# GpSimd's scaling of the last head between its two causal masks

## The chip, the cores and the metric

The program runs on one core of one Trainium2 chip. Its engines are TensorE (PE in the profile, its weight loads PEld), VectorE (DVE), ScalarE (ACT), GpSimd (POOL) and SyncE (SP), which issues all transfers. Each engine works through its own list of instructions in order; they wait for each other by semaphores. The metric is the device time of one execution in microseconds.

## What is computed

A layer norm, then attention and a small feed-forward net on the same normed input, both added to the input. There are 32 batches of 256 tokens with 128 features, 16 heads of width 64 and 4 key heads. Each token and head chooses two of four nodes; a node's positions count only its own members, so a rotary embedding is applied once per node. Cut to what matters:

```python
tk_vals, tk_idx = top_k(logits, 2); tk_w = softmax(tk_vals)
pos = cumsum(member) - member                    # position within the node
for n in range(4):
    qr, kr = rotate(q, pos[..., n]), rotate(k, pos[..., n])
    scores = where(causal & member[..., n], qr @ kr.T * SCALE, -1e9)
    outs.append(softmax(scores) @ v)
y = sum over the two chosen nodes of tk_w * outs
x + y @ wo + ffn(xn)
```

## The kernel before

Of the four nodes only the two chosen ones are computed for each token: "slot" 0 and slot 1. The 256 tokens are two blocks of 128 rows. For the first block only its own 128 keys can be seen ("near" scores, the diagonal block of both), for the second block 256 keys ("far": all scores of the second block). A head's scores stand in `merged`, 768 columns: 0 to 255 near, 256 to 767 far, in each half slot 0 and then slot 1.

All engines run the same loop over batches b, and in it over heads k from 0 to 15; one pass is called step k here. Two batches make one iteration of a hardware loop (14 iterations, so 13 jumps back; batch 0 and the last three stand outside). A head's work is spread over several steps:

- Step k: TensorE makes the far and the near scores (`scores_far` L425, `scores_near` L435). ScalarE copies half of each out of PSUM (`later`, L618, L624), VectorE takes the maximum of the two members (`merge_far` L851, `merge_near` L858), GpSimd puts the causal mask on the diagonal parts (`causal` L1041, first far, then near).
- Step k+1: VectorE takes the row maxima (`largest` L865, far, then near), ScalarE the exponentials of slot 0 into `exp0` (SBUF) and of slot 1 into `p_exp` (PSUM). VectorE inverts the sum of slot 0 (`invert0` L873), GpSimd multiplies slot 0 by it and by the slot's weight (`scale` L1051: one instruction of 128 columns, one of 256, into `scaled`).
- Step k+2: VectorE inverts and weighs slot 1 (L879, L884) and adds both slots to `probs` (`combine` L893, L894). Later TensorE transposes them (L443) and multiplies by the values (L454).

VectorE's order in step k is: far and near maximum of k-1, inverse, weight and `probs` of k-2, far merge of k, first place for other work, inverse of slot 0 of k-1 (L873), second place for other work, near merge of k, and in even steps the rotary product of a query pair (L840). The other work is mostly the routing of a coming batch. Stages of it stand, by a table, at the first and second place of steps 15, 0, 1, 2, 3 and 5:

```python
AFTER = {NH - 1: ((0,), (1, 2))}
NEXT = {0: ((3,), (4,)), 1: ((5, 6), (7, 8)), 2: ((14,), (15,)), 3: ((9,), (10,)), 5: ((11,), (12, 13))}
```

The stages used below: 1 and 2 (`win`, L778 to L785, additions and subtractions of small SBUF tensors), 3 (`mem`, L788, four comparisons with a number), 4 (a cast L791, a copy L792, two small operations L793, L794), 5 and 6 (L796, L798), 7 (two products L800, L801), 12 and 13 (L811, and `wslot` L814), and 14 (L817, L818), after which TensorE can transpose the codes of the next batch (L376). In steps 5 to 8 the second place also holds `fractions` (L832), which TensorE's L394 waits for.

GpSimd's order in step k is: in even steps the rotary product of a key pair (`multiply_k`, L1022), in odd steps the two sums that finish a pair (`add_rotated`, L1032); then the far and the near mask of head k; then `scale` of head k-1.

Of the kernel before, what the change touches and what calls it, by code (L numbers as in the profile page):

```python
# [7 lines left out]
NH, NKV, D, ND = 16, 4, 64, 4  # L8
# [40 lines left out]
def routed_attention_block(nc, x, wq, wk, wv, wr, wo, Win, bin_, W1, b1, W2, b2, Wout, bout, consts, out):  # L49
# [4 lines left out]
    with ctx:  # L54
# [137 lines left out]
        def wait(eng, s, value):  # L192

            if not (isinstance(value, int) and value <= 0):
                eng.wait_ge(s, value)
# [8 lines left out]
        def body(eng, steps, prologue):  # L204

            prologue()
            steps(0, 0, True, True)
            with eng.Fori(0, (B - 4) // 2) as i:
                steps(i * 2 + 1, 1, True, True)
                steps(i * 2 + 2, 0, True, True)  # L210
            steps(B - 3, 1, True, True)
            steps(B - 2, 0, True, False)
            steps(B - 1, 1, False, False)

        def lagged(b, k, lag):

            g = k - lag
            if g < 0:
                return b - 1, g + NH, not first(b)
            return b, g, g < NH  # L220

        def placed(b, hp):

            return qk_in[hp % 4], 64 * (b * 2 + hp // 4 + 1)

        def rotated(b, k, more):

            hp = k // 2 + 2
            return ((b, hp),) if hp < HP else ((b + 1, hp - HP),) if more else ()
# [782 lines left out]
        @block.gpsimd  # L1012
        def _(pool):
            tt, ts = nc.gpsimd.tensor_tensor, nc.gpsimd.tensor_scalar

            def multiply_k(b, hp):

                H, kv = b * HP + hp, hp // 2
                pool.wait_ge(k_kept, b * NKV + kv + 1)
                pool.wait_ge(pair_cs_in[hp % 2], 64 * (b * (HP // 2) + hp // 2 + 1))  # L1020
                wait(pool, rot_made, 2 * H)
                tt(prod_k[:, :, :].rearrange("p c (s i) -> p c s i", s=2),  # L1022
                   k_sb[:, kv % 2].rearrange("p c (o i) -> p c o i", o=1).broadcast_to([128, 2, 2, N]),
                   pair_cs[:, hp % 2].rearrange("p c (s i) -> p c s i", s=2), ALU.mult).then_inc(k_prod, 1)

            def add_rotated(b, hp, what):
                H, r = b * HP + hp, hp % 2
                landed, value = placed(b, hp - 2)
                wait(pool, landed, value)
                pool.wait_ge((q_prod, k_prod)[what], H + 1)  # L1030
                parts = (prod_q[:, r], prod_k)[what]
                tt(rot[:, r, what], parts[:, 0], parts[:, 1], ALU.add).then_inc(rot_made, 1)  # L1032

            def causal(b, g, far):

                G, r = b * NH + g, g % 2
                pool.wait_ge((near_merged, far_merged)[far], G + 1)
                pool.sem_inc(pool_waited, 1)
                rows = merged[:, r, 256:768] if far else merged[:, r, 0:256]
                at = rows.rearrange("p (s j) -> p s j", s=2)[:, :, 128 * far:128 * far + 128]  # L1040
                nc.gpsimd.affine_select(out=at, in_=at, pattern=[[0, 2], [-1, 128]], compare_op=ALU.is_ge, fill=low_fill, base=0,  # L1041
                                        channel_multiplier=1).then_inc((near_masked, far_masked)[far], 1)

            def scale(b, g, par):

                G, r = b * NH + g, g % 2
                pool.wait_ge(recip0_made, G + 1)
                wait(pool, probs_made, G - 1)
                pool.sem_inc(pool_waited, 1)
                for n, cols in ((0, slice(0, 128)), (1, slice(128, 384))):  # L1050
                    ts(scaled[:, r, cols], exp0[:, r, cols], recip0[:, r, n:n + 1], wslot[:, par, n, g, 0:1], ALU.mult, ALU.mult).then_inc(scaled_made, 1)  # L1051

            def prologue():
                nc.gpsimd.memset(qk[:, :, :, :, :], 0.0).then_inc(zeroed, 1)
                pool.wait_ge(weights_in, 16 * WEIGHT_LOADS)
                halves = lambda t: t.rearrange("p (h c f) -> p h c f", c=2, f=F)
                q_from, q_to = halves(wq_sb[:, :]), halves(wq_rot[:, :])
                ts(q_to[:, :, 0], q_from[:, :, 1], -SCALE, None, ALU.mult).then_inc(weights_made, 1)
                ts(q_to[:, :, 1], q_from[:, :, 0], SCALE, None, ALU.mult).then_inc(weights_made, 1)
                k_from = halves(wk_in)  # L1060
                both = lambda v: v.rearrange("p h (o f) -> p h o f", o=1).broadcast_to([128, NKV, 2, v.shape[-1]])
                nc.gpsimd.tensor_copy(wk_two[:, :, :, :], both(wk_in.rearrange("p (h d) -> p h d", h=NKV))).then_inc(weights_made, 1)
                ts(wk_rot[:, :, :, 0:F], both(k_from[:, :, 1]), -1.0, None, ALU.mult).then_inc(weights_made, 1)
                nc.gpsimd.tensor_copy(wk_rot[:, :, :, F:D], both(k_from[:, :, 0])).then_inc(weights_made, 1)
                pool.wait_ge(weights_made, 5)
                ts(wq_sb[:, :], wq_sb[:, :], SCALE, None, ALU.mult).then_inc(weights_made, 1)
                for hp in range(2):
                    multiply_k(0, hp)
                    add_rotated(0, hp, 0)
                    add_rotated(0, hp, 1)  # L1070

            def steps(b, par, more, more2):
                for k in range(NH + (0 if more else 1)):
                    for rb, hp in rotated(b, k, more) if k < NH else ():
                        if k % 2 == 0:
                            multiply_k(rb, hp)
                        else:
                            add_rotated(rb, hp, 0)
                            add_rotated(rb, hp, 1)
                    if k < NH:  # L1080
                        causal(b, k, 1)
                        causal(b, k, 0)
                    lb, g, earlier = lagged(b, k, 1)
                    if earlier:
                        scale(lb, g, par if k >= 1 else 1 - par)

            low_fill = pool.to_reg(-BIG)
            body(pool, steps, prologue)


# [23 lines left out]
```

## Time and profile before

| what | value |
|---|---|
| median of 3 runs | 2814.24 us (2812.19 to 2814.24) |
| profiled execution | 2813.93 us, its span 2812.1 us |
| TensorE busy | 2512.1 us, 89% |
| VectorE busy | 2224.1 us, 79% |
| ScalarE busy | 2247.6 us, 80% |
| GpSimd busy | 2147.3 us, 76% |
| mean granted TensorE clock | 0.991 of full speed |

The shares are means over the whole span. A batch takes about 85 us and passes through stretches in which another engine sets the pace, so what an instruction costs is read from the timeline of its stretch.

### The profile page before, as it was taken

To read this page: it belongs to the slowest core of one execution; us is meant where nothing else is said; L and a number is where in the kernel's file an instruction comes from. 1 tells how busy PE (TensorE), PEld (TensorE's weight loads), DVE (VectorE), ACT (ScalarE), POOL (GpSimd) and SP (SyncE) were. 2 spreads that over 40 slices of the span, in tenths; PEclk is the share of its full clock that TensorE was granted. 3 is DMA by queue.
4 is the path that set the end of the run, shared out by engine and by line. 5 is a ranking of instruction groups with operands and counts; after the bars stand their busy time and mean duration, and the time that the engine had idled before them with its cause. 6 is when DMAs were issued, how large, how long until landed. Compare 5 with 4: busy or idle time off the path is not lost.

```text
span 2812.1 us, 62777 instructions
## 1 busy us (share of the span) xinstructions
PE 2512.1 (89%) x13410; PEld 1995.4 (71%) x13410; DVE 2224.1 (79%) x6211; ACT 2247.6 (80%) x7011; POOL 2147.3 (76%) x2827
## 2 busy tenths in 40 slices
PE   1899999898998989999899998989989899899998
PEld 0677777677776767777677776777767677677786
DVE  4787778887877878778877788878778787888775
ACT  2688888787887878888788887878878788788886
POOL 2787787787787877777777777777878777778785
PEclk9899999999999999999999999999999999999999
DMA  3544444444444544444444444444445444444442
GB/s 99 121 113 107 108 101 108 114 110 106 105 107 101 118 108 103 112 98 111 115 105 108 100 111 109 109 108 105 109 100 117 110 103 115 94 115 115 111 114 51
DMA packets 160875, 300.49 MB, mean 107 GB/s; under 512 B 29649, under 2 KB 55761, under 8 KB 160433
## 3 DMA queue, kind: packets, MB, share of 16 engines
q1 hardware_dynamic: 160432, 295.74, 45.0%
q8 instruction: 138, 2.26, 0.4%
q14 instruction: 305, 2.49, 0.3%
HBM read 14.61 MB, written 4.19 MB: 7 GB/s over the span
## 4 chain that ended last, share of the span: by engine, by line
PE 41%; DVE 22%; ACT 17%; issue 14%; DVEq 1%; POOL 1%; ACTq 1%; POOLq 0%
PE p_far L425 14%; PE p_near L435 8%; DVE neg_max L865 5%; DVE prod_q L840 3%; PE p_misc L465 3%; PE p_pt L443 3%; ACT cs L605 2%; PE p_qk L406 2%; PE p_y L454 2%; PE p_qk L405 2%; DVE mem L788 2%; DVE probs L894 2%; ACT cs L604 2%; DVE cs L832 2%; DVE merged L851 2%
## 5 line engine op out<-in xcount | busy, mean ns | idle before, releaser
L425 PE MATMUL p_far<-qk 128*128 128x256 f32 x4096 | 992.2, 384 | 44.6 <-DVE merged L851 21.7
L425 PEld LDWEIGHTS p_far<-qk 128*128 128x128 f32 x4096 | 757.2, 191 | 159.8 <-DVE merged L851 33.8
L1041 POOL TENSOR_SCALAR_AFFINE_SELECT merged<-merged 128x256 f32<-128x256 f32 x1024 | 417.1, 409 | 533.3 <-DVE merged L858 349.3
L1022 POOL TENSOR_TENSOR prod_k<-k_sb,pair_cs 128x1024 f32<-128x1024 f32 x256 | 605.0, 2363 | 85.9 <-issue 48.4
L435 PE MATMUL p_near<-qk 128*128 128x256 f32 x2048 | 534.8, 384 | 43.6 <-DVE merged L858 41.6
L865 DVE TENSOR_REDUCE neg_max<-merged 128x2 f32<-128x512 f32 (+1 forms) x1024 | 532.0, 546 | 49.5 <-issue 32.0
L851 DVE TENSOR_TENSOR merged<-p_far,later 128x512 f32<-128x512 f32 x512 | 350.4, 684 | 204.1 <-ACT later L618 158.9
L1051 POOL TENSOR_SCALAR scaled<-exp,recip,wslot 128x128 f32<-128x128 f32 (+1 forms) x1024 | 502.9, 501 | 4.2 <-issue 3.0
L618 ACT ACTIVATE later<-p_far 128x512 f32<-128x512 f32 x512 | 303.6, 593 | 247.5 <-PE p_far L425 208.6
L435 PEld LDWEIGHTS p_near<-qk 128*128 128x128 f32 x2048 | 349.8, 191 | 85.0 <-DVE merged L858 58.3
L637 ACT ACTIVATE exp<-merged,neg_max 128x128 f32<-128x128 f32 x512 | 206.1, 402 | 196.5 <-DVE p_exp L879 173.8
L1032 POOL TENSOR_TENSOR rot<-prod_k 128x512 f32<-128x512 f32 x256 | 326.7, 1276 | 0.0
L840 DVE TENSOR_TENSOR prod_q<-p_qk,pair_cs 128x1024 f32<-128x1024 f32 x256 | 311.6, 1217 | 18.0 <-PE p_qk L406 10.8
L1032 POOL TENSOR_TENSOR rot<-prod_q 128x512 f32<-128x512 f32 x256 | 325.1, 1270 | 0.8 <-DVE prod_q L840 0.7
L893 DVE SCALAR_TENSOR_TENSOR probs<-p_exp,coef,scaled 128x128 f32<-128x128 f32 x512 | 179.8, 351 | 135.5 <-POOL scaled L1051 79.8
L443 PE MATMUL p_pt<-cst,probs 128*128 128x128 f32 x1536 | 252.7, 273 | 22.2 <-ACT probsT L646 19.2
L639 ACT ACTIVATE exp<-merged,neg_max 128x256 f32<-128x256 f32 x512 | 256.7, 501 | 0.0
L443 PEld LDWEIGHTS p_pt<-cst,probs 128*128 128x128 f32 x1536 | 197.7, 141 | 82.4 <-issue 30.8
L646 ACT ACTIVATE probsT<-p_pt 128x384 f32<-128x384 f32 x512 | 247.5, 483 | 1.5 <-PE p_pt L443 1.5
L639 ACT ACTIVATE p_exp<-merged,neg_max 128x256 f32<-128x256 f32 x512 | 243.8, 476 | 0.0
L894 DVE SCALAR_TENSOR_TENSOR probs<-p_exp,coef,scaled 128x256 f32<-128x256 f32 x512 | 243.6, 476 | 0.0
L858 DVE TENSOR_TENSOR merged<-p_near,later 128x256 f32<-128x256 f32 x512 | 213.7, 417 | 25.4 <-ACT later L624 23.1
(135 smaller groups left out, 4184.2 us busy)
## 6 DMA issues: line engine op xcount, KB each, us to landing
pair_cs<-cs SPq DMA_DIRECT2D x1024, 128.0 KB, 3.2
qk<-rot SPq DMA_DIRECT2D x512, 256.0 KB
qk<-code SPq DMA_DIRECT2D x512, 16.0 KB
x_ln<-in_L_attn_x_dram SPq DMA_DIRECT2D x32, 128.0 KB, 4.4
x_out<-in_L_attn_x_dram SPq DMA_DIRECT2D x32, 128.0 KB, 2.3
out_dram<-x_out SPq DMA_DIRECT2D x32, 128.0 KB, 3.4
wq_sb<-in_L_attn_wq_dram SPq DMA_DIRECT2D x1, 512.0 KB, 7.7
wo_sb<-in_L_attn_wo_dram SPq DMA_DIRECT2D x1, 512.0 KB, 5.4
```

What stands on the lines that cost most here:

```text
L425: last = mm(bank[:, 256 * s:256 * s + 256], q[:, 256 * s + 128:256 * s + 256], key[:, slot_t, :], start=True, stop=True)
L435: last = mm(near[:, :, s], q[:, 256 * s:256 * s + 128], key[:, :, 0:128], start=True, stop=True)
L443: last = nc.tensor.transpose(p_pt[:, 128 * j:128 * j + 128], probs[:, g % 2, 128 * j:128 * j + 128], ident)
L618: fn(later[:, g % 2, 256:768], p_far1[:, :], ACT.Copy).then_inc(far_kept, 1)
L639: fn(to[:, 128:384], merged[:, g % 2, 256 + 256 * s:512 + 256 * s], ACT.Exp, bias=neg_max[:, r, 2 + s:3 + s], accum_out=total[:, r, 2 + s: ...
L840: tt(prod_q[:, hp % 2].rearrange("p c (s i) -> p c s i", s=2), p_qk[:, :].rearrange("p (c o i) -> p c o i", c=2, o=1).broadcast_to([128, 2 ...
L851: tt(merged[:, r, 256:768], p_far0[:, :], later[:, g % 2, 256:768], ALU.max).then_inc(far_merged, 1)
L865: nc.vector.tensor_reduce(neg_max[:, r, 2 * far:2 * far + 2], merged[:, g % 2, cols].rearrange("p (s j) -> p s j", s=2), AX.X, ALU.max, ne ...
L1022: tt(prod_k[:, :, :].rearrange("p c (s i) -> p c s i", s=2), k_sb[:, kv % 2].rearrange("p c (o i) -> p c o i", o=1).broadcast_to([128, 2, ...
L1032: tt(rot[:, r, what], parts[:, 0], parts[:, 1], ALU.add).then_inc(rot_made, 1)
L1041: nc.gpsimd.affine_select(out=at, in_=at, pattern=[[0, 2], [-1, 128]], compare_op=ALU.is_ge, fill=low_fill, base=0, channel_multiplier=1). ...
L1051: ts(scaled[:, r, cols], exp0[:, r, cols], recip0[:, r, n:n + 1], wslot[:, par, n, g, 0:1], ALU.mult, ALU.mult).then_inc(scaled_made, 1)
```

## The change

In each of GpSimd's steps the scaling of head k-1 moves from behind both masks of head k to a place between the far and the near mask. The function itself, what it waits for and what it writes stay as they are.

```diff
                     if k < NH:
                         causal(b, k, 1)
-                        causal(b, k, 0)
                     lb, g, earlier = lagged(b, k, 1)
                     if earlier:
                         scale(lb, g, par if k >= 1 else 1 - par)
+                    if k < NH:
+                        causal(b, k, 0)
```

The orders of the other engines are unchanged. On GpSimd the list of an odd step, here step 15 of a batch, was the following. The instruction on 128x2x128 elements is the far mask, the one on 128x256 the near mask, `scaled` the two of `scale`.

```order
L1032 TENSOR_TENSOR rot<-prod_q 128x512
L1032 TENSOR_TENSOR rot<-prod_k 128x512
L1041 AFFINE_SELECT merged<-merged 128x2x128
L1041 AFFINE_SELECT merged<-merged 128x256
L1051 TENSOR_SCALAR scaled<-exp,recip,wslot 128x128
L1051 TENSOR_SCALAR scaled<-exp,recip,wslot 128x256
```

The same step of the changed kernel:

```order
L1032 TENSOR_TENSOR rot<-prod_q 128x512
L1032 TENSOR_TENSOR rot<-prod_k 128x512
L1041 AFFINE_SELECT merged<-merged 128x2x128
L1051 TENSOR_SCALAR scaled<-exp,recip,wslot 128x128
L1051 TENSOR_SCALAR scaled<-exp,recip,wslot 128x256
L1041 AFFINE_SELECT merged<-merged 128x256
```

The two instructions of `scale` have changed places with the near mask, which is now the last of its step. An even step of GpSimd begins with the key product instead of the two sums; before:

```order
L1022 TENSOR_TENSOR prod_k<-k_sb,pair_cs 128x1024
L1041 AFFINE_SELECT merged<-merged 128x2x128
L1041 AFFINE_SELECT merged<-merged 128x256
L1051 TENSOR_SCALAR scaled<-exp,recip,wslot 128x128
L1051 TENSOR_SCALAR scaled<-exp,recip,wslot 128x256
```

And in the changed kernel:

```order
L1022 TENSOR_TENSOR prod_k<-k_sb,pair_cs 128x1024
L1041 AFFINE_SELECT merged<-merged 128x2x128
L1051 TENSOR_SCALAR scaled<-exp,recip,wslot 128x128
L1051 TENSOR_SCALAR scaled<-exp,recip,wslot 128x256
L1041 AFFINE_SELECT merged<-merged 128x256
```

What follows on GpSimd in the next step, the two sums or the key product, now stands behind the near mask instead of behind `scale`.

## Rows read from the trace of the kernel before

**Rows 1.** The page, the chain that ended last, shares by engine.

```profile
PE 41%; DVE 22%; ACT 17%; issue 14%; DVEq 1%; POOL 1%; ACTq 1%; POOLq 0%
```

**Rows 2.** Windows: stretch, its length, busy us of each engine, granted clock, DMA.

```profile
1446.00:1463.00 17.00, 13.97 (x75) 10.62 (x73) 15.69 (x48) 10.84 (x40) 13.74 (x18) 1.00 0.58 137
```

**Rows 3.** Waits: who for whom, us in total, times, longest.

```profile
POOL merged L1041 <- DVE merged L858: 349.3, 477, 1.8
...
DVE probs L893 <- POOL scaled L1051: 79.8, 228, 0.6
...
DVE probs L893 <- DVE coef L884: 44.0, 238, 0.2
```

**Rows 4.** Timeline of GpSimd, steps 15 and 0: start, length, what, [idle before].

```profile
1444.89 0.41 POOL L1041 TENSOR_SCALAR_AFFINE_SELECT merged<-merged 128x256 f32<-128x256 f32 x1 [1.41 <-DVE merged L858]
...
1445.29 0.98 POOL L1051 TENSOR_SCALAR scaled<-exp,recip,wslot 128x128 f32<-128x128 f32 x2
...
1446.24 2.36 POOL L1022 TENSOR_TENSOR prod_k<-k_sb,pair_cs 128x1024 f32<-128x1024 f32 x1
...
1450.31 0.41 POOL L1041 TENSOR_SCALAR_AFFINE_SELECT merged<-merged 128x256 f32<-128x256 f32 x1 [1.35 <-DVE merged L858]
```

**Rows 5.** Timeline of VectorE in the same steps.

```profile
1443.23 0.16 DVE L873 RECIPROCAL recip<-total 128x2 f32<-128x2 f32 x1
...
1443.57 0.22 DVE L780 TENSOR_TENSOR win<-ge 128x64 f32<-128x64 f32 x1
...
1443.83 0.22 DVE L782 TENSOR_TENSOR win<-win,ge 128x32 f32<-128x32 f32 x1
...
1446.41 0.35 DVE L893 SCALAR_TENSOR_TENSOR probs<-p_exp,coef,scaled 128x128 f32<-128x128 f32 x1 [0.38 <-PE p_pt L443]
...
1447.67 1.53 DVE L788 TENSOR_SCALAR mem<-win 128x32 f32<-128x32 f32 x4
...
1449.11 0.15 DVE L873 RECIPROCAL recip<-total 128x2 f32<-128x2 f32 x1
...
1449.38 0.19 DVE L792 COPY slot<-mem 128x32 f32<-128x32 f32 x1
...
1449.60 0.21 DVE L794 TENSOR_TENSOR low<-mem 128x32 f32<-128x32 f32 x1
...
1449.72 0.42 DVE L858 TENSOR_TENSOR merged<-p_near,later 128x256 f32<-128x256 f32 x1
```

**Rows 6.** Groups by line and shape: count, busy us, mean ns, idle before.

```profile
L1051 POOL TENSOR_SCALAR scaled<-exp,recip,wslot 128x256 f32<-128x256 f32 x512 | 283.7, 554 | 0.0
L1051 POOL TENSOR_SCALAR scaled<-exp,recip,wslot 128x128 f32<-128x128 f32 x512 | 229.0, 447 | 4.2 <-issue 3.0 <-DVE recip L873 1.2
```

**Rows 7.** A timeline at another batch's step 0, and the group of L798.

```profile
1362.35 2.35 POOL L1022 TENSOR_TENSOR prod_k<-k_sb,pair_cs 128x1024 f32<-128x1024 f32 x1 [3.80 <-issue]
1362.49 2.76 DVE L788 TENSOR_SCALAR mem<-win 128x32 f32<-128x32 f32 x4
...
L798 DVE TENSOR_TENSOR slot<-mem,slot 128x128 f32<-128x128 f32 x32 | 14.5, 452 | 1.1
```

**Rows 8.** Timeline of VectorE and TensorE in step 1.

```profile
1455.03 0.28 DVE L801 TENSOR_TENSOR sel<-slot,lg 128x128 f32<-128x128 f32 x1
...
1456.15 1.13 PE L435 MATMUL p_near<-qk 128*128 128x256 f32 x4 [0.57 <-DVE merged L858]
```

**Rows 9.** Timeline of GpSimd, VectorE and TensorE in step 5.

```profile
1473.45 0.41 POOL L1041 TENSOR_SCALAR_AFFINE_SELECT merged<-merged 128x256 f32<-128x256 f32 x1 [0.22 <-DVE merged L851]
...
1473.83 0.22 DVE L814 TENSOR_TENSOR wslot<-se,ssum 128x64 f32<-128x64 f32 x1
...
1474.76 0.39 PE L394 MATMUL p_misc<-posT,freq_bf 96*128 96x256 bf16 x2 [1.61 <-DVE cs L832]
```

**Rows 10.** Timeline of GpSimd and VectorE in steps 3 and 4.

```profile
1465.09 0.41 POOL L1041 TENSOR_SCALAR_AFFINE_SELECT merged<-merged 128x256 f32<-128x256 f32 x1 [0.23 <-DVE merged L858]
...
1466.61 0.35 DVE L893 SCALAR_TENSOR_TENSOR probs<-p_exp,coef,scaled 128x128 f32<-128x128 f32 x1 [0.39 <-POOL scaled L1051]
...
1468.80 0.42 DVE L858 TENSOR_TENSOR merged<-p_near,later 128x256 f32<-128x256 f32 x1 [0.44 <-ACT later L624]
```

## The prediction

> **What bounds the kernel now.** I read the chain that ended last first. By engine it is 41% TensorE, 22% VectorE, 17% ScalarE and only 1% GpSimd [rows 1]: the order on GpSimd can matter only through the engines that wait for it or share something with it. The stretches come next. From 1446 to 1463 us (steps 0 to 2 of a batch) TensorE is busy for 13.97 of 17.00 us and VectorE for 15.69 [rows 2]: there VectorE sets the pace, since beside its heads it does the routing of the next batch. The waits show what the change aims at: GpSimd waits for the near merge 477 times, 349.3 us in all or 0.73 us each, and VectorE waits for the scaled slot 228 times, 0.35 us each. Where the scaled slot is not late VectorE still waits 44.0/238 = 0.18 us for its own coefficients, so a timely scale is worth about 0.2 us a time [rows 3]. Last I read the timelines of both engines around one batch boundary [rows 4, 5]. The reader is to see two things in them: GpSimd's long idle time (1.41 us in step 15) is exactly the time in which VectorE does routing between its reciprocal L873 and its near merge L858; and the four `mem` instructions L788 take 1.53 us, because they begin while GpSimd's key product L1022 still runs and end after it.
>
> **What the change does to the order.** No instruction is added or removed. In each of the 511 steps that have both, the scale's two instructions (0.447 and 0.554 us, 0.98 together [rows 4, 6]) go in front of the near mask. The data for them are there in time: VectorE makes the reciprocal before the near merge in the same step. A waiting GpSimd instruction starts 0.17 us after VectorE ends (near merge 1449.72 + 0.42 = 1450.14, mask 1450.31 [rows 4, 5]); I use this also from reciprocal to scale. GpSimd's step ends earlier by what it waited, at most 0.98 us. No DMA is moved and VectorE's, ScalarE's and TensorE's orders stay.
>
> **Near masks that come late.** Where GpSimd waited little, the near mask now stands behind 0.98 us of scaling. In step 3 the wait is 0.23, so the mask is 0.98 - 0.23 = 0.75 us later [rows 10]. After an even head VectorE has a query product and the far maximum to do first, and the delay is hidden. After an odd head the near maximum, and then `probs`, are late by 0.75, of which the removed wait for the scaled slot gives 0.39 - 0.18 = 0.2 back: 0.55. It is hidden in the next step, where VectorE waits 0.44 us for ScalarE's copy before its near merge, 1468.80, and a little before the reciprocal [rows 10]. I take nothing for these delays. If this cover is gone, one such place costs up to 0.55; the bounds are 0 and 0.55 per odd head with a short wait, of which a batch has up to eight; I count five like step 3.
>
> **The collision.** VectorE does not run freely beside GpSimd. The key product at 1362.35 lasts until 1364.70, and four `mem` instructions of 32 columns, which VectorE begins at 1362.49, last 2.76 us. L798, a subtraction of two SBUF tensors that stands under the far mask in nearly every batch, takes 452 ns in the mean; L801, of the same 128 columns but beside an idle GpSimd, takes 0.28 us [rows 7, 8]. So what reads two SBUF tensors (and the copies and scalar operations like `mem`) waits until GpSimd's instruction ends. The change puts 0.98 us of GpSimd work exactly where such instructions stand, in steps 15, 0, 1 and 5. No row shows the scale itself beside one; the masks and the products are the nearest rows, and I take the scale to hold them as well, piece by piece.
>
> The Trainium skill, "SBUF — State Buffer", section "Who interferes with whom", says that a VectorE instruction with two SBUF inputs contends with a GpSimd instruction that reads SBUF, that copies and tensor-scalar operations may too, and that the later one is fully blocked. The masks and products here agree (452 ns against 0.28 us); for the scale no run shows it yet. By that rule every instruction below that meets a piece waits to its end, and the sum would be the upper one, +29 us, 2843.
>
> Step 15, one batch [rows 4, 5]. The reciprocal ends at 1443.23 + 0.16 = 1443.39, the scale runs from 1443.56, its first piece to 1444.01, its second to 1444.54. `win` L780 (1443.57) is held to 1444.01 and its successor L782, which began 0.26 us after it, is held by the second piece to 1444.54, ending 0.06 later, at 1444.60 instead of 1444.05. Loss 0.55 at the near merge and near mask (bounds 0.35, one piece, and 0.9, if L780 waits for both). GpSimd's key product then starts 0.98 - 0.55 = 0.43 earlier and ends at 1448.17 instead of 1448.60. `probs` L893 was held at 1446.41 by TensorE; by its own coefficients it could start 0.2 earlier, so it is late by only 0.35. The `mem` instructions begin at 1448.02 instead of 1447.67, so the product holds them for 0.15 instead of 0.93. After its end they took another 1449.20 - 1448.60 = 0.60, the far mask included; now they end between 1448.17 + 0.60 = 1448.77 and, where the mask comes in later, about 1448.95. I take the later: 0.25 us gained up to here (0.45 by the lower bound of step 15; 0.1 lost by its upper one). In the 13 batches that begin with the loop's jump the `mem` instructions or the cast wait for the product's whole rest (2.76 us above), and the gain is also the product's, about 0.4 or less; I use 0.25 for all.
>
> Step 0. After the reciprocal (1449.11 to 1449.26 before) come a cast, the copy L792, L793 and L794, all done 0.55 later; GpSimd's scale would start at 1449.43. L793 is held to 1449.88, L794 by the second piece to 1450.41, and ends at 1450.47 instead of 1449.81: 0.66, or 0.76 where L792 is caught too. If two slip in between the pieces, 0.3. I take 0.7.
>
> Step 1: L801 (1455.03) meets the first piece at its very start; held, it loses 0.3, otherwise nothing. I take 0.2. The near merge behind it is what TensorE waits for, 0.57 us at 1456.15 [rows 8], so VectorE's delay is TensorE's.
>
> Step 2: `probs` no longer waits for the scaled slot: 0.2 gained.
>
> Step 5: `wslot` L814 (1473.83) begins as the far mask ends (1473.45 + 0.41) and the scale would follow; held by its first piece it ends 0.33 later, otherwise nothing. I take 0.2. TensorE waits 1.61 us for what VectorE does next [rows 9], so this too is on the path.
>
> Sum for a batch: -0.25 + 0.7 + 0.2 - 0.2 + 0.2 = +0.65 us; routing for a next batch is done 31 times: +20 us. By the upper values (0.76, 0.3, 0.33) it is 0.94, +29 us; with step 15 at its own upper bound 1.3, +40. With the lower ones (0.3, 0, 0 and -0.45 in front) it is -0.35, -11 us. The profiled execution took 2813.93 us (2812.1 in the span, 1.8 around it), 0.3 under the median of 2814.24, so its sums serve for the median: 2813.9 + 20 = 2834, and I forecast 2835.
>
> **Rivals.**
> *The scale doesn't hold VectorE* (faster). If only masks and products do, step 15 costs nothing, the key product ends 0.98 us earlier, at 1447.62, before the `mem` instructions begin at 1447.67, and these end 0.65 us earlier; with the 0.2 of step 2 that is 0.85 x 31 = 26 us: 2788. For it: the 0.9 us hold in rows 5 is real and is on the path. Against it: GpSimd's masks, which read one SBUF tensor as the scale does, hold L798. The point of decision is the hold in step 0: under 0.1 us there, the kernel is faster.
> *Holds and relief cancel.* VectorE's short instructions slip in between the two pieces, the lower values hold in some steps, and the time stays at 2803 to 2823. For it: L788's second instruction is sometimes let through, since the four of 1362.49 end only 0.4 after the product.
> *Late near masks come through.* If the cover of 0.44 behind an odd head fails at two of the five places, 2 x 0.55 x 31 = 34 us come on top: 2869. For it: ScalarE is 17% of the chain, and its exponentials start from the near maximum. Against it: in step 4 VectorE waits for ScalarE, which waits for TensorE.
>
> **How the numbers follow.** The forecast's case (holds as summed, 2822 to 2855) gets 0.61, the cancelling one 0.15, the faster one 0.15, the late masks 0.09. The range 2803 to 2858 leaves out the faster case and most of the last; the likeliest case's own is 2822 to 2855. No change is within 0.2%, 5.6 us, which is what a measurement of this kernel can tell: half of the cancelling case and a little of the first, 0.10. Faster: 0.15 and a little of the cancelling case, 0.18. Slower: the rest, 0.72.
>
> **What would show it.** In the profile after: the win group L780 to L785 and L793, L794, each near 0.2 us before, with means of 0.3 to 0.6; L788 (1.53 for four) shorter; the wait of `probs` for the scaled slot gone from the waits; TensorE's waits for the near merge and for L832 longer. The forecast is wrong if those small instructions keep their lengths, or if TensorE's waits in steps 4 and 8 to 14 grow.

## The result, and the profile after

The changed kernel takes 2792.11 us (median of 6 runs, 2790.78 to 2793.08); the kernel before, beside it on the same chip, 2814.22 (2812.19 to 2816.0). The ratio is 0.9922 [0.9909, 0.9934]: 22 us faster, where 2835 and a range from 2803 were forecast. What came is the first rival: the scale hardly holds VectorE. The profiled execution took 2790.78 us, 2789.0 of them in the span.

In the chain that ended last TensorE's share grows to 49% against [rows 1], VectorE's shrinks to 20% and ScalarE's to 13%. Steps 0 to 2 of the same batch in the view of stretches (ends rounded, columns as in [rows 2]):

```profile
1435.70:1451.30 15.60, 13.55 (x74) 10.38 (x75) 14.83 (x48) 10.71 (x39) 13.58 (x18) 1.00 0.59 139
```

VectorE, at 14.83 of 15.60 us, still sets the pace there. That part of the prediction stands. Now the waits (who for whom, us in total, times, longest), against [rows 3]:

```profile
DVE neg_max L865 <- POOL merged L1041: 110.2, 204, 1.0
...
POOL merged L1041 <- DVE merged L858: 18.7, 65, 0.9
```

The change does what it says. GpSimd's wait for the near merge falls from 349.3 us to 18.7, and VectorE's wait for the scaled slot has left the list. In return VectorE waits 110.2 us for masked scores (15.3 before), the late near masks of the prediction. These waits alone say nothing of the time: experiment `e4_rest` has most of the removed ones and gains nothing.

The time is found in VectorE's routing instructions. Their groups of before that moved (count, busy us, mean ns, idle before; L798 is in [rows 7]):

```profile
L788 DVE TENSOR_SCALAR mem<-win 128x32 f32<-128x32 f32 x128 | 54.9, 496 | 0.0
L791 DVE CAST mem_bf<-mem 128x128 bf16<-128x128 f32 x32 | 13.8, 432 | 0.1
L796 DVE TENSOR_TENSOR slot<-mem,low 128x32 f32<-128x32 f32 x32 | 12.0, 376 | 0.0
L800 DVE TENSOR_TENSOR sel<-slot,lg 128x128 f32<-128x128 f32 x32 | 9.4, 292 | 0.0
L782 DVE TENSOR_TENSOR win<-win,ge 128x32 f32<-128x32 f32 x32 | 7.0, 220 | 1.1
```

And the same of the changed kernel, with L798 and the scale's two shapes against [rows 6]:

```profile
L788 DVE TENSOR_SCALAR mem<-win 128x32 f32<-128x32 f32 x128 | 36.3, 352 | 0.0
L800 DVE TENSOR_TENSOR sel<-slot,lg 128x128 f32<-128x128 f32 x32 | 11.8, 370 | 0.0
L782 DVE TENSOR_TENSOR win<-win,ge 128x32 f32<-128x32 f32 x32 | 11.0, 343 | 1.1
L798 DVE TENSOR_TENSOR slot<-mem,slot 128x128 f32<-128x128 f32 x32 | 9.5, 296 | 1.1
L791 DVE CAST mem_bf<-mem 128x128 bf16<-128x128 f32 x32 | 8.1, 254 | 0.1
L796 DVE TENSOR_TENSOR slot<-mem,low 128x32 f32<-128x32 f32 x32 | 7.7, 241 | 0.0
L1051 POOL TENSOR_SCALAR scaled<-exp,recip,wslot 128x256 f32<-128x256 f32 x512 | 288.7, 564 | 0.0
L1051 POOL TENSOR_SCALAR scaled<-exp,recip,wslot 128x128 f32<-128x128 f32 x512 | 240.6, 470 | 93.5 <-DVE recip L873 74.1 <-issue 2.7
```

`mem` (L788) is 18.6 us shorter in all, the cast behind it (L791) 5.7, L798 and L796 together 9.3. Of these small instructions only L782 (+4.0, 0.125 a time) and L800 (+2.4) are clearly longer.

Not all of this is time won. Behind the 13 jumps of the hardware loop the stretch from `mem` to L794 takes 30.7 us in all instead of 41.0, but VectorE idles 11.2 us longer ahead of it (the line of before, then that of after):

```profile
DVE neg_max L865 <- issue: 32.0, 13, 2.7
DVE neg_max L865 <- issue: 43.2, 13, 3.8
```

From the near merge of step 15 to that of step 0 the 13 places with a jump take 8.94 us in the mean before and 8.95 after, the 18 without one 5.31 and 4.36. So in this trace the relief of `mem` pays only where no jump stands in front.

The scale itself is slightly longer, 470 ns instead of 447 and 564 instead of 554. The timeline of both engines shows why, first for the step 15 and the step 0 that [rows 4, 5] show (start, length, what, [idle before]):

```profile
1432.63 0.16 DVE L873 RECIPROCAL recip<-total 128x2 f32<-128x2 f32 x1
...
1432.97 0.22 DVE L780 TENSOR_TENSOR win<-ge 128x64 f32<-128x64 f32 x1
...
1433.03 1.14 POOL L1051 TENSOR_SCALAR scaled<-exp,recip,wslot 128x128 f32<-128x128 f32 x2
...
1433.23 0.35 DVE L782 TENSOR_TENSOR win<-win,ge 128x32 f32<-128x32 f32 x1
...
1433.48 0.21 DVE L783 TENSOR_TENSOR win<-win,ge 128x32 f32<-128x32 f32 x1
...
1434.41 0.41 POOL L1041 TENSOR_SCALAR_AFFINE_SELECT merged<-merged 128x256 f32<-128x256 f32 x1 [0.25 <-DVE merged L858]
...
1434.79 2.36 POOL L1022 TENSOR_TENSOR prod_k<-k_sb,pair_cs 128x1024 f32<-128x1024 f32 x1
...
1435.73 0.35 DVE L893 SCALAR_TENSOR_TENSOR probs<-p_exp,coef,scaled 128x128 f32<-128x128 f32 x1 [0.18 <-PE p_pt L443]
...
1436.99 0.73 DVE L788 TENSOR_SCALAR mem<-win 128x32 f32<-128x32 f32 x4
...
1437.63 0.15 DVE L873 RECIPROCAL recip<-total 128x2 f32<-128x2 f32 x1
...
1438.02 1.11 POOL L1051 TENSOR_SCALAR scaled<-exp,recip,wslot 128x128 f32<-128x128 f32 x2 [0.35 <-DVE recip L873]
...
1438.12 0.22 DVE L794 TENSOR_TENSOR low<-mem 128x32 f32<-128x32 f32 x1
...
1438.26 0.42 DVE L858 TENSOR_TENSOR merged<-p_near,later 128x256 f32<-128x256 f32 x1
```

Count each from the reciprocal's end, 1432.79 here and 1443.39 before. L780 has started before the scale does and is not held; L782 is held 0.13; L783, under the second piece, is not. So the near mask stands at +1.62 instead of +1.50, 0.12 later, while the key product starts at +2.00 instead of +2.85. When `mem` begins (+4.20, before +4.28) the product has 0.16 us to go instead of 0.93, and `mem` takes 0.73 instead of 1.53. From reciprocal to reciprocal it is 5.00 us instead of 5.88: `mem` gives 0.80, `probs` (L893), which waits 0.18 instead of 0.38, gives 0.20, and L782 takes 0.13. The profile names TensorE for both of these waits of `probs`. But before, `probs` starts 0.14 us after the end of the scale (1445.29 + 0.98 = 1446.27, and 1446.41), as it does in step 2 (1457.64 and 1457.78), where the same wait is put down to the scaled slot; so here too it was probably the scaled slot. In step 0, L794 keeps its 0.2 us under a running scale, and the near merge starts 0.48 after the reciprocal's end, before 0.46.

Step 1, of which [rows 8] show L801 and TensorE:

```profile
1442.75 0.29 DVE L798 TENSOR_TENSOR slot<-mem,slot 128x128 f32<-128x128 f32 x1
1442.76 0.55 POOL L1041 TENSOR_SCALAR_AFFINE_SELECT merged<-merged 128x256 f32<-128x256 f32 x1 [0.37 <-DVE merged L851]
...
1443.07 0.38 DVE L800 TENSOR_TENSOR sel<-slot,lg 128x128 f32<-128x128 f32 x1
...
1443.37 0.28 DVE L801 TENSOR_TENSOR sel<-slot,lg 128x128 f32<-128x128 f32 x1
1443.40 1.11 POOL L1051 TENSOR_SCALAR scaled<-exp,recip,wslot 128x128 f32<-128x128 f32 x2
...
1444.49 1.13 PE L435 MATMUL p_near<-qk 128*128 128x256 f32 x4 [0.39 <-DVE merged L858]
```

Here the mask loses to L798 (0.55 us instead of 0.41), and L800 meets its rest. L801 keeps 0.28 under the scale, and TensorE waits 0.39 for the near merge, before 0.57. In step 5 L814 is free too, and TensorE's wait behind it is 1.60 as against 1.61 in [rows 9]:

```profile
1461.97 0.22 DVE L814 TENSOR_TENSOR wslot<-se,ssum 128x64 f32<-128x64 f32 x1
...
1461.99 1.06 POOL L1051 TENSOR_SCALAR scaled<-exp,recip,wslot 128x128 f32<-128x128 f32 x2
...
1462.90 0.39 PE L394 MATMUL p_misc<-posT,freq_bf 96*128 96x256 bf16 x2 [1.60 <-DVE cs L832]
```

Step 3 has what the prediction called a late near mask; [rows 10] are its rows of before:

```profile
1454.38 0.42 DVE L865 TENSOR_REDUCE neg_max<-merged 128x2 f32<-128x256 f32 x1 [0.66 <-POOL merged L1041]
...
1456.94 0.42 DVE L858 TENSOR_TENSOR merged<-p_near,later 128x256 f32<-128x256 f32 x1 [0.27 <-ACT later L624]
```

VectorE waits 0.66 us for the mask, and gets part of it back at the next near merge, where it waits 0.27 for ScalarE instead of 0.44.

From one near merge's end to the next, in the mean over 28 batches (the third to the thirtieth), step 15 goes from 5.67 us to 5.79, step 0 from 7.05 to 6.49, step 1 from 5.99 to 5.77 and step 2 from 4.26 to 4.07; in the mean the other twelve together hardly move (0.02). That is -0.84 a batch; 31 times it would be 26 us, and 23 were measured in the span. Summed over all batches, step 0 gives 16.9 us, step 1 6.8 and step 2 5.7, and step 15 costs 3.9; the rest costs 2.8, of which 2.2 stand in steps 4 and 6 of the first batch, and 0.4 is gained ahead of the first near merge.

### The profile page after: what moved, and what is told of

It is laid out like the page before. It is cut to its first block, busy times and chain, and to the rows that moved or that the text cites. A ratio compares the mean times of both kernels' runs of the same rounds, so it can differ in the third digit from the quotient of the medians.

```text
span 2789.0 us, 62777 instructions
## 1 busy us (share of the span) xinstructions
PE 2508.9 (90%) x13410; PEld 1992.1 (71%) x13410; DVE 2192.5 (79%) x6211; ACT 2250.2 (81%) x7011; POOL 2177.1 (78%) x2827
## 4 chain that ended last, share of the span: by engine, by line
PE 49%; DVE 20%; ACT 13%; issue 11%; DVEq 1%; POOL 1%; ACTq 0%; DMA 0%; SPq 0%; POOLq 0%
PE p_far L425 18%; PE p_near L435 9%; DVE neg_max L865 4%; DVE prod_q L840 4%; PE p_pt L443 3%; PE p_misc L465 3%; PE p_y L454 3%; PE p_qk L412 2%; ACT cs L605 2%; DVE cs L832 2%; PE p_qk L406 2%; PE p_qk L405 2%; DVE merged L851 2%; ACT cs L604 2%; PE p_qk L413 2%
## 5 line engine op out<-in xcount | busy, mean ns | idle before, releaser
L865 DVE TENSOR_REDUCE neg_max<-merged 128x2 f32<-128x512 f32 (+1 forms) x1024 | 536.9, 546 | 155.0 <-POOL merged L1041 110.2
L1041 POOL TENSOR_SCALAR_AFFINE_SELECT merged<-merged 128x256 f32<-128x256 f32 x1024 | 426.5, 416 | 295.9 <-DVE merged L851 235.1
L1051 POOL TENSOR_SCALAR scaled<-exp,recip,wslot 128x128 f32<-128x128 f32 (+1 forms) x1024 | 519.5, 517 | 93.5 <-DVE recip L873 74.1
L893 DVE SCALAR_TENSOR_TENSOR probs<-p_exp,coef,scaled 128x128 f32<-128x128 f32 x512 | 179.7, 351 | 94.1 <-DVE coef L884 85.9
```

Of the source, the lines that this page charges most:

```text
L865: nc.vector.tensor_reduce(neg_max[:, r, 2 * far:2 * far + 2], merged[:, g % 2, cols].rearrange("p (s j) -> p s j", s=2), AX.X, ALU.max, ne ...
```

## The experiments

**In which steps the gain is made.** Four kernels scale between the masks in some steps only, and keep the order of before in the others:

```diff
-                        causal(b, k, 0)
+                        if not (k == 15):
+                            causal(b, k, 0)
                     lb, g, earlier = lagged(b, k, 1)
                     if earlier:
                         scale(lb, g, par if k >= 1 else 1 - par)
+                    if k < NH and (k == 15):
+                        causal(b, k, 0)
```

The condition is `k == 15`, `k == 0`, `k == 1`, and for the fourth all the other steps.

> Scale stands between the masks in step 15 alone; elsewhere behind both. Theory A (GpSimd's key product of step 0 starts and ends earlier, so VectorE's four mem instructions are held less): L788 sums to about 36 to 40 us instead of 54.9, L782 costs 4 us more, the kernel gains 12 to 16 us: 2798 to 2802. Theory B (the gain is that probs no longer wait for the scaled slot, wherever they did): step 15 hardly has that wait, no change, 2812 to 2816.

Measured: 2798.68 us against 2812.12, ratio 0.9957 [0.9944, 0.9971], -13.4 us. Its `mem`:

```profile
L788 DVE TENSOR_SCALAR mem<-win 128x32 f32<-128x32 f32 x128 | 35.7, 348 | 0.0
```

`mem` is relieved by 19.2 us, as in the full change, for 3.9 of L782 (10.9 us), while L798 and L796 keep their length of before (14.3 and 12.1). Step 0 is 0.93 us shorter at the 18 places without a jump, where the full change has 0.95; at the 13 with one it is 0.35 shorter in this trace.

> Scale between the masks in step 0 alone. Theory A (GpSimd's two sums and the far mask of step 1 end or start before VectorE's L796 and L798): L796 and L798 fall from 376 and 452 ns to about 207 and 296, the kernel gains 7 to 10 us: 2804 to 2807. Theory B: probs of the following step did not wait for the scaled slot, no change.

Measured: 2805.29, 0.9976 [0.9967, 0.9985], -6.8 us. L798 falls to 9.5 us and L796 to 7.7 as in the full change, and L800 rises to 11.8: the far mask holds it, since the scale of step 1 is not moved here. GpSimd, done earlier in step 0, ends the sums that step 1 begins with before L796, and its far mask comes only with L798. The prediction did not have this gain.

> Scale between the masks in step 1 alone. Both theories give the 0.2 us of the probs in step 2, 31 times, less 2.4 us for L800 held by the scale: a gain of 2 to 6 us, 2808 to 2812.

Measured: 2806.24, 0.9977 [0.9968, 0.9986], -5.9 us. That is a little more than expected: L800 keeps its 9.4 us. VectorE's waits for the scaled slot fall from 228 to 193, about one a batch: the 0.2 us of step 2, which times 31 is 6.2.

> Scale between the masks in all steps but 15, 0 and 1. Theory A: no routing of VectorE stands beside what moves except in step 5, no change: 2812 to 2816. Theory B: some 197 of the 228 waits of probs for the scaled slot lie here, so most of the gain stays: about 2795.

Measured: 2815.35, 1.001 [1.0001, 1.0019], +3 us. This is the run that keeps one from a false conclusion. Its waits of `probs` for the scaled slot:

```profile
DVE probs L893 <- POOL scaled L1051: 13.2, 35, 0.6
```

The wait of 79.8 us is down to 13.2, and nothing is won: outside steps 15, 0 and 1 the wait that the change removes was not on the path. The four differences add up to -23 us, the full change has -22; so the parts add up.

**What the hold is.** Behind the end of the kernel before, 24 trials let VectorE add 32 columns of two SBUF tensors again and again while GpSimd runs one form: the scale's pair, a scale of 1024 columns, a mask of 256, a sum of 512. In half of them the adds run back to back when GpSimd starts ("dense"), in the other half they come a little later. The trials make the run longer; only their rows count.

```diff
+    ins = tt(probs[:, j // 12, 32 * (j % 12):32 * (j % 12) + 32], later[:, 0, 0:32], later[:, 1, 0:32], ALU.add)
+    if j == (3 if dense else 0):
+        ins.then_inc(mb_go, 1)
...
+    pool.wait_ge(mb_go, n)
+    if form == 0:
+        ts(scaled[:, 0, 0:128], exp0[:, 0, 0:128], recip0[:, 0, 0:1], wslot[:, 1, 0, 0, 0:1], ALU.mult, ALU.mult)
+        last = ts(scaled[:, 0, 128:384], exp0[:, 0, 128:384], recip0[:, 0, 0:1], wslot[:, 1, 0, 0, 0:1], ALU.mult, ALU.mult)
```

> The kernel before with 24 short trials behind its end: VectorE adds pairs of SBUF tensors of 32 columns, GpSimd does one thing meanwhile: the two scale instructions, a scale of 1024 columns, a mask of 256, a sum of 512. In half of the trials VectorE's adds come back to back, in the other half they begin behind a maximum of 512 columns, while GpSimd is at work. Theory H1 (as forecast: an instruction of GpSimd holds VectorE for its whole length): an add that meets the scale waits up to 0.45 and 0.55 us, the pair costs VectorE about 1 us. Theory H2 (only while it streams, and the first to stream goes first): by the two shapes' means, 0.447 and 0.554 us, a scale streams 0.84 ns a column behind 0.34 us of start; the pair costs VectorE at most 0.1 + 0.2 us, its start nothing, and back-to-back adds make GpSimd's pieces longer instead. The scale of 1024 columns takes about 1.2 us and holds for 0.86 of it; the sum of 512 columns, 1.27 us, holds for nearly all of it in both theories.

The add unheld (a group of nine), the pair's first piece and two adds beside dense adds, an add at the second piece in a late trial, and the scale of 1024 columns, late and then dense, from the trial kernel:

```profile
L1021 DVE TENSOR_TENSOR probs<-later 128x32 f32<-128x32 f32 x9 | 1.0, 179 | 0.0
...
2819.39 0.93 POOL L1113 TENSOR_SCALAR scaled<-exp,recip,wslot 128x128 f32<-128x128 f32 x1 [1.46 <-DVE probs L1021]
...
2820.05 0.31 DVE L1021 TENSOR_TENSOR probs<-later 128x32 f32<-128x32 f32 x1
...
2820.61 0.41 DVE L1021 TENSOR_TENSOR probs<-later 128x32 f32<-128x32 f32 x1
...
2812.32 0.39 DVE L1021 TENSOR_TENSOR probs<-later 128x32 f32<-128x32 f32 x1
...
2827.83 1.20 POOL L1116 TENSOR_SCALAR prod_k<-prod_q,recip,wslot 128x1024 f32<-128x1024 f32 x1 [1.46 <-DVE probs L1021]
...
2836.98 1.68 POOL L1116 TENSOR_SCALAR prod_k<-prod_q,recip,wslot 128x1024 f32<-128x1024 f32 x1 [1.86 <-DVE probs L1021]
...
2837.64 1.05 DVE L1021 TENSOR_TENSOR probs<-later 128x32 f32<-128x32 f32 x1
```

The scale does hold an add, but by 0.31 - 0.18 = 0.13 us in its first piece and 0.41 - 0.18 = 0.23 in its second (0.21 in the late trial), not by 0.447 and 0.554. The scale of 1024 columns, which takes 1.20 us, holds one add by 1.05 - 0.18 = 0.87, and that add begins 0.66 after GpSimd's instruction did: the adds before it passed. Beside dense adds GpSimd's instruction takes 1.68 instead of 1.20 us and the first piece 0.93 instead of 0.447: it is GpSimd that waits 0.48 there (in five of the six dense trials of these two forms; in the sixth the scale of 1024 columns takes 1.32, and the held add begins 0.33 after it). So in these records the scale holds VectorE only in its last part, which grows with its columns, and not while it starts.

The Trainium skill, "SBUF — State Buffer", section "Who interferes with whom", has the one that issues first keep the shared pair of ports for the whole instruction and the other one fully blocked. The 0.66 us in which adds pass a scale already begun do not agree with "first" and "whole" as the trace shows them; the hold of 0.87 us agrees with "blocked". The measurement decides.

The mask and the sum in the same trials:

```profile
2850.23 0.41 POOL L1119 TENSOR_SCALAR_AFFINE_SELECT merged<-merged 128x256 f32<-128x256 f32 x1 [1.91 <-DVE probs L1021]
2850.28 0.40 DVE L1021 TENSOR_TENSOR probs<-later 128x32 f32<-128x32 f32 x1
...
2866.97 1.59 POOL L1121 TENSOR_TENSOR rot<-prod_q 128x512 f32<-128x512 f32 x1 [1.75 <-DVE probs L1021]
2867.32 1.29 DVE L1021 TENSOR_TENSOR probs<-later 128x32 f32<-128x32 f32 x1
```

A mask of 256 columns holds an add by 0.22 us, a sum of two tensors of 512 columns by 1.11; the sum's record is 1.59 us long here, 1.26 in the late trials, so GpSimd waits there too. The forms that the prediction put the scale beside, masks and products, differ by that much.

**Giving back the gain.** The changed kernel, with 1.1 us of other work for GpSimd behind the near mask of step 15, so that the key product comes at least as late as before:

```diff
+                    if k == 15:
+                        for part in (slice(0, 256), slice(256, 512)):
+                            ts(spare[:, part], wq_rot[:, part], bin_sb[:, 0:1], bout_in[:, 0:1], ALU.mult, ALU.mult)
```

> The changed kernel with 1.1 us of needless GpSimd work at the end of step 15: two scalings of 256 columns into a spare tensor that nothing reads. Theory A (the largest part of the gain is that GpSimd ends step 15 earlier, so that the key product of step 0 ends before VectorE's mem instructions): the product is as late as before the change, L788 is back near 55 us, and about the 13 us of step 15 are lost: 2803 to 2808. Rival (the gain is in probs or in the masks' place): no change, 2792.

Measured: 2808.36 us against 2813.34, 0.998 [0.9971, 0.9989]; of the change's 22 us 5 are left. `mem`, a line further down in this kernel:

```profile
L789 DVE TENSOR_SCALAR mem<-win 128x32 f32<-128x32 f32 x128 | 54.3, 491 | 0.0
```

`mem` is back at 54.3 us, while the relief of step 1 stays (L796 7.7 us, L798 9.5). In the mean of 14 places without a jump the key product ends 5.60 us after the reciprocal of step 15 (5.21 before, 4.37 in the changed kernel), and `mem` 6.21 after it (5.81 and 4.82): `mem` follows the product. So the other work goes 0.39 too far, and some 3 of the lost us stand in step 15, where it makes L785 (L786 in this kernel) 306 ns long instead of 211. `probs` of step 0 waits only 0.18 us here too, and that gains nothing by itself. That the key product's end is what the larger part hangs on is shown in both directions, by this run and by `e1_only15`.

**The hold taken away in another way.** The routing stages with `mem` come in step 15, ahead of the key product, with GpSimd's order of before:

```diff
-            AFTER = {NH - 1: ((0,), (1, 2))}
-            NEXT = {0: ((3,), (4,)), 1: ((5, 6), (7, 8)), ...
+            AFTER = {NH - 1: ((0,), (1, 2, 3, 4))}
+            NEXT = {0: ((), ()), 1: ((5, 6), (7, 8)), ...
...
-                for stage in (0, 1, 2):
+                for stage in (0, 1, 2, 3, 4):
```

> The order on GpSimd is that of before; VectorE's routing stages 3 and 4 (mem, cast, copy, L793, L794) move from step 0 to the end of step 15's routing, where GpSimd stands idle. Theory A (VectorE's short instructions were held by the key product of step 0, on the path): L788 falls from 54.9 to about 24 us, L791 from 13.8 to 7.3, and the kernel gains 20 to 36 us without any change on GpSimd: 2778 to 2794. Rival (the gain of the change is GpSimd's earlier end itself): no change, 2810 to 2816.

Measured: 2800.91 against 2815.32, 0.9952 [0.9938, 0.9965], -14 us, less than expected. The hold moved on, to the next reader of two SBUF tensors:

```profile
L796 DVE TENSOR_TENSOR slot<-mem,low 128x32 f32<-128x32 f32 x32 | 30.6, 956 | 0.0
L788 DVE TENSOR_SCALAR mem<-win 128x32 f32<-128x32 f32 x128 | 15.8, 192 | 1.1
```

`mem` is free at 15.8 us, and L796 has 18.6 us more than before.

**Looking for a better version.** Both changes together:

> The changed kernel with the same move of stages 3 and 4 to step 15. Theory A: what is left of the hold there (36.3 - 24 us in L788, 1 in L791) goes, some of it comes back as short holds by the scale in step 15: 2779 to 2790, little different from the early mem alone. Rival: as the changed kernel, 2792.

Measured: 2788.19, 0.9903 [0.9888, 0.9918].

The scale between the masks in steps 15, 0 and 1 alone, where it pays (the condition above with `k in (15, 0, 1)`):

> Scale between the masks in steps 15, 0 and 1 alone. Theory A: the three gains add (13.4 + 6.8 + 5.9 = 26 us) and the other steps' loss of some 3 us is left out: 2786 to 2790, at or a little under the changed kernel's 2792.

Measured: 2787.9, 0.9899 [0.9884, 0.9914].

That, with `mem` in step 15 as well (both diffs above):

> Scale between the masks in steps 15, 0 and 1, and routing stages 3 and 4 at the end of step 15's routing. Theory A: the 12 us that L788 still loses there go, some come back in L796 and L798 (held by the sums and the mask of step 1, now that VectorE reaches them sooner): 2780 to 2786.

Measured: 2787.83, 0.991 [0.9894, 0.9925]. `mem` falls to 16.7 us, but L798 is back at 15.0 and L796 at 9.7: what one gives the other takes.

And with the next stages put forward one place too:

```diff
-            NEXT = {0: ((), ()), 1: ((5, 6), (7, 8)), ...
+            NEXT = {0: ((), (5, 6)), 1: ((), (7, 8)), ...
```

> As the one with stages 3 and 4 in step 15, and stages 5 and 6 (L796, L798) behind the reciprocal of step 0 instead of at the first place of step 1, where GpSimd's sums end. Theory A: L796 and L798 stay at 207 and 296 ns, nothing is left of the holds in steps 0 and 1: 2776 to 2783. Rival (they meet the scale or the rest of the key product in step 0 instead): as with stages 3 and 4 alone or slower.

Measured: 2797.33, 0.9943 [0.9929, 0.9956], some 10 us slower than the one above. L798, now in step 0, is held by that step's far mask, 15.2 us in all, so nothing is won there; and step 2 takes 4.31 us instead of 4.07, 7 us in 31 batches. VectorE waits there for the near mask of step 1, 0.26 us in the mean against 0.02 in the run above:

```profile
DVE neg_max L865 <- POOL merged L1041: 24.0, 72, 0.8
```

In the run above it was 42 times and 16.1 us, and the waits of `probs` for the scaled slot are 190 in both. So a late near mask, in the mean hidden in the changed kernel, does come through here. The other 2 us I did not follow.

The three others, near 2788, are not told apart from the changed kernel: their intervals overlap with its own.

## Why the prediction was wrong

The step that failed is the one that takes the scale to hold VectorE "as well, piece by piece", each instruction to the end of the piece that it meets. Everything with a plus sign in the sum rested on it.

- Step 15: forecast 0.55 lost, measured 0.12. L780 escaped: it begins 0.06 us before the scale, which starts 0.24 us after the reciprocal and not 0.17, and by the trials it would have passed the piece's first 0.3 us in any case. L782 lost 0.13. The second piece held nothing: in its last 0.2 us VectorE was already at the near merge, which keeps its 0.41 us.
- So the key product came 0.85 earlier instead of 0.43, `mem` lost its hold nearly whole, and step 0 gained 0.95 by itself at the 18 places without a jump. At the 13 with one it gained nothing in this trace, where the sum took 0.25 as everywhere.
- Step 0: forecast 0.7 lost, measured 0.02 up to the near merge. This was the named point of decision of the first rival: under 0.1 us there, the kernel is faster. It decided as written.
- Step 1: forecast 0.2 lost at L801, measured 0; and 0.23 gained by L796 and L798, a term that the sum does not have. Step 5: forecast 0.2, measured 0.
- Step 2: forecast 0.2 gained, measured 0.19.
- Late near masks: they came (110.2 us of waits) and were hidden, as forecast; `e4_rest` bounds what they cost at the 3 us by which it is slower, and steps 3 to 14 do not move in the mean of the 28 batches.

By its own sign the forecast is wrong: of L780, L782 to L785, L793 and L794, for which it wanted means of 0.3 to 0.6 us, only L782 has one (343 ns). One reading was off as well: the four `mem` of 1362.49 end at 1365.25, 0.55 and not 0.4 after the product's 1364.70 [rows 7]. And `probs` at 1446.41, read as held by TensorE, probably waited for the scaled slot.

The rows for a better size were at hand. The scale of 128 columns takes 447 ns and that of 256 takes 554 [rows 6]: 107 ns for 128 columns more. So the columns take about 0.11 and 0.21 us, and 0.34 of each piece is start. The trials measured holds of 0.13 and 0.21 to 0.23. I took a duration for a hold. With these the terms with a plus sign nearly vanish, and the sum becomes the first rival's, whose 2788 is 4 us under what was measured. That it comes so near is in part luck: it counts the relief of `mem` at all 31 places, 13 of which gave nothing in the trace, and lacks the 6.8 us of step 1.

That rival's reason was half right: it said the scale holds nothing. It holds, briefly, and VectorE's short instructions one behind the other often make GpSimd wait instead (1.14 and 1.11 us for the pair instead of 0.98).

## What to carry to other kernels

When two engines contend, price the hold by the part of the instruction that grows with its size, got from two shapes of the same line, and not by its duration. Look for what the earlier end of an engine relieves downstream, a long two-tensor product above all, before counting what the moved piece may hold. A large wait that a change removes is worth nothing until a run with that part alone shows it: here 67 us of removed waits gave no gain, and one wait a batch gave 6 us. And count a gain place by place: the same relief was worth nearly 1 us in a step 0 without a jump, and in the same trace nothing behind one.

## What the runs showed of the hardware

- A GpSimd scale holds a VectorE add of two SBUF tensors by 0.13 us (128 columns), 0.21 to 0.23 (256) and 0.87 (1024); its first 0.3 us or so lets adds pass. A sum of two tensors of 512 columns, 1.26 us alone, holds an add by 1.11.
- VectorE's adds back to back delay a GpSimd scale by 0.48 us in five of six trials (0.12 in the sixth), though it began first by the records. That L782 is held and L783 is not fits the trials: L782 meets the end of the first piece at 1433.51, L783 the start of the second. Why GpSimd gets in earlier in one trial than in another I did not settle.
